# Five reorderings in the setup of a four-layer conditioned transformer block: row store, hyper loads, ternary sum, squares

### What does this kernel compute?

```python
# layer 0: layernorm, shifted by a row made from the condition
out = (x - mean) * rsqrt(var + 1e-5) * weight + bias + tanh(cond @ lin_w.T + lin_b)[:, None, :]
x = out * weight + bias
# layer 1: rms norm scaled and shifted by the condition, attention with 16 heads of 16, then SwiGLU
x = x + a_alpha * attention(ada_rmsnorm(x, cond, attn_gamma_w, attn_beta_w), W_q, W_k, W_v, W_o)
x = x + f_alpha * (silu(h @ gate_w.T) * (h @ hidden_w.T) @ out_w.T + out_b)   # h = ada_rmsnorm(x, cond, ...)
# layer 2: an adapter whose weights are made per sequence from the condition ("hyper")
Wd_b = Wd + 0.1 * (cond @ Wdd.T + bdd).reshape(B, 128, 256)
Wu_b = Wu + 0.1 * (cond @ Wdu.T + bdu).reshape(B, 256, 128)
x = x + relu(x @ Wd_b.T + bd) @ Wu_b.T + bu
# layer 3: gated up projection, 8-bit activations and ternary weights on the way down
scale = 1.0 / clip(mean(abs(down_w)), 1e-5); wq = clip(round(down_w * scale), -1, 1) / scale
x = quantised(val * gelu(gate)) @ wq.T + x
```

### What does the change do?

Five moves, with no operation added or taken away. (1) SP issues hyper load 0 ahead of `wdn`. (2) In iteration 0 SP issues the store of `rows` ahead of load 6 instead of behind it, and issues load 7, with what `hyper_run` ties to it, right behind load 6 instead of behind the loads of `c0` and `alpha`. (3) The sum over `wdn` moves on VectorE behind `xl` and the first hyper copy, and on TensorE behind fill 1. (4) The three rounding steps of `wdn` move back, each to a place between later VectorE operations. (5) On ScalarE the squares of the first sequence come ahead of the first rounding of `wqkv`.

```diff
@@ -347,10 +347,11 @@
...
                 whole("wqkv")
+                hyper_load(0)
                 sp.dma_start(wdn.rearrange("p (k n) -> p k n", k=FT), d["wdn"].rearrange("(k p) n -> p k n", p=P)
                              ).then_inc(s["wdn_loaded"], 16)
-                for n in range(3):
-                    hyper_load(n)
+                hyper_load(1)
+                hyper_load(2)
                 whole("wo")
@@ -362,7 +363,7 @@
...
             if i == 0:
-                hyper_run(range(7, 9))
+                hyper_run(range(8, 9))
                 chunk("wgh", 1)
@@ -390,9 +391,9 @@
...
                     chunk("wgh", 0)
-                    hyper_run(range(6, 7))
                     sp.wait_ge(s["row_steps"], 5)
                     sp.dma_start(d["rows"], rows[:, :, :]).then_inc(s["rows_stored"], 16)
+                    hyper_run(range(6, 8))
 
@@ -846,7 +847,6 @@
...
                     hyper_fill(0)
-                    down_sum()
             if ffn:
@@ -880,6 +880,7 @@
...
                 hyper_fill(1)
+                down_sum()
             if front:
@@ -985,8 +986,6 @@
...
             nc.scalar.copy(c0[:, :], ST[:, 0, 0:D]).then_inc(s["c0_first"], 1)
-            act.wait_ge(s["wqkv_loaded"], 16)
-            projection_high(0)
 
@@ -1135,6 +1134,8 @@
...
                           ).then_inc(s["ss1_ready"], 1)
+                    act.wait_ge(s["wqkv_loaded"], 16)
+                    projection_high(0)
                     projection_high(1)
@@ -1552,7 +1553,6 @@
...
             projection_low(1)
-            down_mean()
 
@@ -1656,8 +1656,7 @@
...
                 projection_low(2)
-                down_quantise()
-                down_cut()
+                down_mean()
             if i == 0:
@@ -1682,12 +1681,14 @@
...
                     hyper_copy(1)
-                    down_trits()
+                    down_quantise()
                 low_parts(a, 1)
...
                 setup_other_columns()
+                down_cut()
                 setup_gates()
+                down_trits()
             if i == 0:
```

### Where does the old version spend its time?

One profiled execution on the slowest core, in us unless ns is written; L12 is line 12 of the kernel. 1 busy time (PEld: TensorE's weight loads), 2 busy tenths in 40 slices (PEclk: granted clock), 3 DMA queues, 4 the chain that ended last, 5 costly groups with the idle time before them and its releaser, 6 DMA issues.

```text
span 312.2 us, 5412 instructions; the slowest of 8 cores (305.4 to 312.2 us)
## 1 busy us (share of the span) xinstructions
PE 272.0 (87%) x2048; PEld 208.2 (67%) x2048; DVE 195.9 (63%) x408; ACT 170.0 (54%) x355; POOL 91.5 (29%) x102
## 2 busy tenths in 40 slices
PE   1559886778779998999998999999899879999994
PEld 0325443236438686787787898878688768899872
DVE  5667778237656992746899436398963316783475
ACT  2504374434746787566775764667846334644523
POOL 5101004098111199812030721300204124044200
PEclk9999999659989999999999999999999979999999
DMA  7998949999963250120000001100000020000000
GB/s 141 347 299 301 324 137 239 330 354 275 281 271 135 36 186 2 51 73 14 1 2 33 3 2 35 53 0 0 3 36 0 2 67 0 2 1 2 0 34 34
DMA packets 10389, 32.03 MB, mean 103 GB/s; under 512 B 1266, under 2 KB 5171, under 8 KB 7804
## 3 DMA queue, kind: packets, MB, share of 16 engines
q1 hardware_dynamic: 10134, 31.62, 32.6%
q10 hardware_dynamic: 230, 0.08, 0.1%
HBM read 29.58 MB, written 2.11 MB: 102 GB/s over the span
## 4 chain that ended last, share of the span: by engine, by line
PE 62%; DMA 16%; DVE 9%; SPq 4%; POOL 3%; ACT 3%; issue 2%; DVEq 0%; ACTq 0%
PE M L446 17%; DMA hload<-in_hyper 14%; PE ST L446 6%; PE TB L435 5%; PE S L435 3%; PE OB L446 3%; PE OB L531 3%; PE M L579 3%; PE OB L435 3%; PE S L484 2%; PE TB L472 2%; PE ST L515 2%; DMA rows_scratch<-rows 2%; POOL hl L1818 2%; DVE mx L1388 1%
## 5 line engine op out<-in xcount | busy, mean ns | idle before, releaser
L1818 POOL TENSOR_TENSOR hl<-hf,hh 128x256 fp32r<-128x256 f32 x32 | 26.3, 822 | 79.7 <-ACT hh L1042 79.5
L1388 DVE TENSOR_REDUCE mx<-S 128x4 f32<-128x1024 f32 x32 | 39.0, 1219 | 5.8 <-PE S L484 5.7
L1123 ACT ACTIVATE probs<-ST 128x1024 f32<-128x1024 f32 x32 | 32.9, 1029 | 1.6 <-PE ST L515 1.1
L579 PE MATMUL M<-hload,cond 128*32 128x512 f32 x128 | 20.5, 718 | 10.8 <-DMA hload<-in_hyper 10.8
L446 PE MATMUL M<-bh,wgh_hi 128*128 128x256 f32 x96 | 27.6, 310 | 0.0
L446 PE MATMUL M<-bh,wgh_lo 128*128 128x256 f32 x96 | 25.0, 282 | 0.0
L1025 ACT CAST kq_t<-TB 128x512 fp32r<-128x512 f32 x32 | 18.8, 587 | 8.4 <-PE TB L472 8.4
L446 PEld LDWEIGHTS M<-bh,wgh_hi 128*128 128x128 f32 x96 | 18.2, 190 | 4.7 <-issue 2.1
L1582 DVE SCALAR_TENSOR_TENSOR gp<-th,M 128x256 f32<-128x256 f32 x24 | 10.1, 420 | 17.8 <-ACT th L1105 17.8
L1030 ACT CAST kq_t<-TB 128x256 fp32r<-128x256 f32 x32 | 11.9, 371 | 16.5 <-PE TB L499 16.5
L1795 POOL TENSOR_TENSOR r<-v,half 128x2 f32<-128x2 f32 x15 | 10.9, 728 | 28.8 <-DVE v L1616 28.0
(11 more groups left out here) (282 smaller groups left out, 776.4 us busy)
## 6 DMA issues: line engine op xcount, KB each, us to landing
hload<-in_hyper SPq DMA_DIRECT2D x16, 1024.0 KB, 12.5
wgh_in<-in_wgh SPq DMA_DIRECT2D x2, 1024.0 KB, 11.7
wup_in<-in_wup SPq DMA_DIRECT2D x2, 1024.0 KB, 5.7
xin<-in_x SPq DMA_DIRECT2D x4, 256.0 KB, 4.8
wdn<-in_wdn SPq DMA_DIRECT2D x1, 1024.0 KB, 11.4
hyp_scratch<-hout SPq DMA_DIRECT2D x32, 32.0 KB
wout_in<-in_wout SPq DMA_DIRECT2D x1, 1024.0 KB, 17.5
frow<-rows_scratch SPq DMA_DIRECT2D x4, 256.0 KB, 3.6
```

The costliest lines, as they stand in the source:

```text
L579: mm = pe.matmul(fill_bank(n)[g * GROUP:(g + 1) * GROUP, :], cond2[:, :], hload[buf][:, g, :], start=True, stop=True)
L1123: A(probs[:, p % P_BUFS, :, :, :].rearrange("p h k q -> p (h k q)"), ST[:, :, :].rearrange("p h n -> p (h n)"), ACT.Exp, scale=SCORE_SCALE ...
L1388: dve.tensor_reduce(mx[:, :, 2 * p:2 * p + 2], S[:, :, :].rearrange("p h (t n) -> p t h n", t=T), AX.X, ALU.max).then_inc(s["max_ready"], 1)
L1818: pool.tensor_tensor(hl[:, f, :], hf[:, f % 2, :], hh[:, f, :], ALU.subtract).then_inc(s["hl_ready"], 1)
```

### What were the times without the change?

| | before |
|---|---|
| median of 3 runs | 316.1 us (313.36 to 316.46) |
| profiled execution, its own time | 313.95 us |
| its span, slowest core (core 6) | 312.2 us; the cores lie between 305.4 and 312.2 |
| busy PE / DVE / ACT / POOL | 272.0 / 195.9 / 170.0 / 91.5 us |
| read from HBM per core | 29.58 MB |
| SP's issue of `rows`, of load 7, of load 8 | 37.91, 45.07, within 0.9 us of load 7 |

### What was predicted before the run?

Hyper loads were taken to bound the kernel up to about 91 us, TensorE behind that. Early moves counted 0 and the store's lost transfer time 5.5 us: 316.1 - 5.5 = 310.6 us, between 306.0 and 314.5.

### Did it help?

Change in run time: -0.55%.

| | before | with the change |
|---|---|---|
| median of 12 runs | 313.96 us | 312.23 us |
| ratio to before, 95% interval | | 0.9945 (0.9921 to 0.9968) |
| profiled execution, its own time | 313.95 us | 312.75 us |
| its span, slowest core (core 6 in both) | 312.2 us | 311.0 us |
| the other cores' spans | 305.4 to 310.9 us | 304.3 to 310.2 us |

The kernel is faster by 0.55%, that is 1.7 us, where 5.5 us were forecast; the direction is right, and 312.2 us lies in the stated range. Ratios here are formed from executions in which no die (half of the eight cores) ran at a lowered clock, so medians over all executions need not divide to them.

A forecast was written before the change was run, and what follows sets the result against it.

The forecast's parts named there:

- The store of the rows is the move that counts: From 39 to 55 us: SP stands 6.21 us behind the store, costing 4.6 and 2.1 us of transfer time at 330 GB/s.
- Fills 7 to 9 lose their waits and part of the slow clock: Up to 70 us: loads 7 to 9 land some 5 us earlier; waits of 5.6 us and part of the slow clock go.
- The queue stays full, and the gain is the lost transfer time: Loads up to 14 are bound by the transfer rate, so the gain is between 4 and 7 us, taken as 5.5.
- What is won early is carried to the end: Behind about 91 us TensorE bounds the kernel, so the early gain, taken as 5.5 us, stays to the end.
- The moves before 30 us count 0: Load 0, squares and ternary steps: 0 in all, as fill 1 still waits for its load, landing at 24.0 us.
- The way to a slower kernel that was named: Shared memory rate lands load 14 as late; clock loss near 24 us costs 0.9 us: 317.0 us; chance of slower 0.05.

### Why the prediction had the direction right and three times the size

The main cause of the measured outcome: the earlier store did bring the loads forward, by 4.5 us at the fourteenth fill (fill 13, mean of the cores), but of these only 1.1 us were left at the last one. TensorE then waited longer for load 14 (1.6 us lost up to the start of fill 14) and ran at the half clock behind that wait on five of eight cores (1.8 us lost up to fill 15). With fill 14 moved one slot later, behind other work, the same change took 0.9841 of the kernel before (0.9754 to 0.9928) instead of 0.9945; that move on the kernel before took 0.9988.

That 312.2 us lies in the forecast range of 306.0 to 314.5 says little, and is in part luck. The forecast of 310.6 us started from 316.1, the median of three runs of the kernel before; over twelve runs that kernel takes 313.96 us, which lies in the range too, and from there the forecast gain of 5.5 us gives 308.5. The likeliest outcome, faster by over 1% (0.72), did not come, but the one within 1% (0.23).

- **The store of the rows is the move that counts, by the hole in the transfers behind it: right for the transfers and the fills, not shown for the time.** The wait of 6.21 us behind the store left the chain, the slice from 39 to 47 us moves 273 instead of 137 GB/s, and with the store and the two loads alone moved the kernel took 0.9956 of the time before and had the same early gain (fill 13 at 80.79 us against 85.16). But the other moves alone, without any such gain, measured nearly the same, 0.9962.
- **Fills 7 to 9 lose their waits and part of the slow clock: right for that stretch.** On the slowest core they wait 0.50 us for loads instead of 5.64, at the full clock. Over the cores less was won: fill 9 still waits 1.54 us in the mean (3.11 before) and runs below the full clock on three of them.
- **The queue stays full, and the gain is the lost transfer time, 4.6 + 2.1 us, taken as 5.5: too large.** On the slowest core the transfers brought 0.94 MB more from 32 to 56 us, 2.8 us at 330 GB/s, and fill 14 starts 2.8 us earlier. The slice from 47 to 55 us won nothing (228 against 239 GB/s). The queue did not stay full, as each load needs the buffer of the fill three before it: load 6 was issued as fill 3 ended, at 39.50 instead of 35.62 us, and loads 7 to 9 as fills 4 to 6 ended. From 56 to 88 us the transfer engines are busy all the time in both kernels (share 0.99 on that core), so what wasn't won by then isn't won later. That nothing more can be had from the memory there was not tested; the fullest slice of the changed kernel moves 363 GB/s. The Trainium skill (HBM Reference, Specifications) gives about 358 GB/s as a core's share when both of a pair stream; the trace agrees for that slice, while the slices from 70 to 86 us, with the transfer engines as busy, have 306 and 246.
- **What is won early is carried to the end: this is the step that failed.** The work behind the wait for load 14 isn't of fixed length: it depends on TensorE's clock, and that on the idle time before it. An earlier TensorE meets a load that doesn't come as much earlier, waits longer (load 14: 1.92 us in the mean of the cores instead of 0.43), and pays for the wait once more. On the slowest core load 14 was issued 4.9 us earlier, but took 13.70 us to land instead of 11.68. There TensorE was busy for 4.60 of the 8 us from 80 to 88, and the next 8 us had a granted clock of 0.50, the level of 1.2 GHz; the way from fill 14 to fill 15 took 13.1 us, against 9.1 on the cores at the full clock of 2.4 GHz (this core had 10.7 before the change). With eight extra matmuls on TensorE ahead of the wait for load 14 that way came back to 9.1 us on all cores, but they cost as much as they won: fill 15 started no earlier (97.68 against 97.63 us in the mean). The Trainium skill (TensorE: Matmul & The Clock Gate, HAM oscillation) describes this course, a wait for a transfer that lets the clock fall so that the next work starts cold; the trace agrees, with 36 matmuls in those 8 us against 83 on a core that kept its clock.
- **The moves before 30 us count 0: not settled.** Alone they took 0.9962 (0.9931 to 0.9993), but of the sixteen fills only fill 0 comes earlier by them (15.80 instead of 18.33 us in the mean). That fill 1 would still have to wait for its load was right: with the whole change it waits 1.62 us in the mean instead of 0.04, and on the slowest core it and the projection behind it ran at the half clock. The prediction named that loss of clock only as part of the way to a slower kernel.
- **The way to a slower kernel that was named** had load 14 landing as late as before, since the cores share the memory's rate, and one fill's worth of clock lost near 24 us. Both happened in part: load 14's fill moved by 2.9 us where fill 13 moved by 4.5. Why load 14 took longer to land stays open. The clock was lost a second time, behind fill 14, which was not named.

### What carries over to other kernels?

Follow an early gain, core by core, through the chain to the last point that it must pass, and ask at each whether the next arrival moves as far: where TensorE comes earlier than its data, the wait grows, and the clock behind it can cost more than the wait. Read the granted clock of the stretch behind every long wait as a price that the change can move from one place to another. A repair that is worth nothing alone (fill 14 one slot later, 0.9988) can be what a change needs to keep its gain (about 0.985 instead of 0.9945, from few runs).

### What did the runs show of the hardware that was not expected?

A short wait can lose more time behind it than in it: with the change, waits of 2.06 to 3.21 us on five cores were followed by a way to fill 15 that was 1.5 to 4.0 us longer than the 9.1 us of the cores that had waited 0.72 to 1.20 us. The wait alone doesn't decide it: with only the store and the loads moved, two cores ran fill 13 at the full clock and waited 0.90 and 0.84 us for load 14; the first then ran at a granted clock of 0.50 to 0.54 and needed 13.0 us to fill 15, the second kept its clock and needed 9.1.
